# Taking the Mamba-2 step sizes out of the z product: 264 and 256 columns over three PSUM banks

**Profile.** How to read it: one execution, slowest core, us unless ns; L and a number is a source line. 1 busy time by engine, 2 the same in 40 slices (tenths; PEclk the granted TensorE clock), 3 DMA queues, 4 the chain that set the end, 5 groups by cost and what they waited for, 6 DMA issues and landing times.

```text
span 1031.5 us, 17892 instructions
## 1 busy us (share of the span) xinstructions
PE 935.3 (91%) x5984; PEld 805.4 (78%) x5984; DVE 821.9 (80%) x2135; ACT 574.2 (56%) x935; POOL 357.5 (35%) x349
## 2 busy tenths in 40 slices
...
GB/s 144 71 63 61 11 2 11 12 11 1 12 1 31 1 12 1 12 23 1 11 1 31 1 11 1 12 24 1 11 1 31 1 12 1 2 21 1 1 22 11
DMA packets 13845, 17.82 MB, mean 17 GB/s; under 512 B 1712, under 2 KB 10416, under 8 KB 13744
## 3 DMA queue, kind: packets, MB, share of 16 engines
...
q10 hardware_dynamic: 864, 0.03, 0.1%
...
## 4 chain that ended last, share of the span: by engine, by line
PE 80%; DVE 10%; ACT 5%; issue 4%; POOL 1%; DMA 0%; ACTq 0%; POOLq 0%; DVEq 0%
PE fb L1070 33%; PE db L1070 16%; PE mb L1070 14%; PE mb L1194 5%; PE mb L1203 3%; PE mb L1185 2%; DVE lmat L840 2%; PE mb L1209 1%; PE mb L1150 1%; ACT L691 1%; PE mb L1177 1%; DVE xc L866 1%; DVE stage L1033 1%; ACT xc L651 1%; PE mb L1112 1%
## 5 line engine op out<-in xcount | busy, mean ns | idle before, releaser
L562 POOL TENSOR_TENSOR hl<-hid,hl 128x512 fp32r<-128x512 f32 (+1 forms) x144 | 178.4, 1240 | 435.1 <-ACT hl L698 435.1
L1070 PE MATMUL fb<-x1t,wg 128*128 128x512 f32 (+1 forms) x864 | 216.5, 386 | 8.7 <-issue 4.6
L1070 PE MATMUL db<-wd,hl 128*128 128x256 f32 x1536 | 210.2, 286 | 3.6 <-POOL hl L562 3.6
L1070 PE MATMUL fb<-x1t,wu 128*128 128x512 f32 (+1 forms) x864 | 204.3, 372 | 3.2 <-ACT hid L691 2.4
L1070 PEld LDWEIGHTS db<-wd,hl 128*128 128x128 f32 x1536 | 192.1, 188 | 15.0 <-issue 8.4
L1070 PEld LDWEIGHTS fb<-x1t,wu 128*128 128x128 f32 x864 | 150.8, 189 | 36.9 <-ACT hid L691 6.6
L1070 PEld LDWEIGHTS fb<-x1t,wg 128*128 128x128 f32 x864 | 145.5, 189 | 41.9 <-issue 13.1
L974 DVE TENSOR_TENSOR hid<-fb,hid 128x512 f32<-128x512 f32 (+1 forms) x144 | 90.5, 628 | 67.0 <-PE fb L1070 62.4
L698 ACT ACTIVATE hl<-hid 128x512 fp32r<-128x512 f32 (+1 forms) x144 | 83.7, 581 | 96.2 <-DVE hid L974 73.1
L866 DVE SCALAR_TENSOR_TENSOR xc<-raw,cw,xc 128x256 f32<-128x256 f32 x288 | 118.8, 482 | 15.0 <-ACT xc L651 13.9
L691 ACT ACTIVATE hid<-fb 128x512 f32<-128x512 f32 (+1 forms) x144 | 78.8, 548 | 82.8 <-PE fb L1070 74.8
...
## 6 DMA issues: line engine op xcount, KB each, us to landing
...
cb<-in_conv_b ACTq DMA_DIRECT2D x1, 3.0 KB, 3.6
```

What stands on the lines that cost most here:

```text
L562: pool.tensor_tensor(hl[:, hs, n % 2, 1, :], hid[:, hs, n % 2, :], hl[:, hs, n % 2, 0, :].bitcast(F32), ALU.subtract).then_inc(s["lo"], 1)
L1070: last = pe.matmul(ps, lhs(a, k), rhs(b, k), start=start and n == 0, stop=stop and n == len(todo) - 1, skip_group_check=check)
```

**Timings so far.**

| what | value |
|---|---|
| median of 3 launches (lowest, highest) | 1031.8 us (1031.66, 1034.52) |
| the profiled execution's own time | 1033.27 us |
| its span in the profile | 1031.5 us |
| TensorE (PE) busy | 935.3 us, 91% |
| VectorE (DVE) busy | 821.9 us, 80% |
| ScalarE (ACT) busy | 574.2 us, 56% |
| GpSimd (POOL) busy | 357.5 us, 35% |
| mean granted TensorE clock | 0.966 of full speed |

**Task.**

```python
x = L0_attn_u                                   # (4, 1024, 256), float32
x = x + _layernorm(mamba2(_layernorm(x)))       # every _layernorm over the last axis, without weights
x = x + _layernorm(ffn(_layernorm(x)))          # NVFP4 weights, MLP_DIM = 2048, gated by a tanh gelu
...
zxbcdt = u @ in_proj_kernel                     # 256 -> 512 (z) + 768 (xBC) + 8 (dt)
z = zxbcdt[..., :D_INNER]
xBC = zxbcdt[..., D_INNER:D_INNER + CONV_DIM]
dt = zxbcdt[..., D_INNER + CONV_DIM:]
xBC = _causal_conv1d_silu(jnp.transpose(xBC, (0, 2, 1)), conv1d_weight, conv1d_bias)
...
dt = jax.nn.softplus(dt + dt_bias)
A = -jnp.exp(A_log)
...                                             # chunked scan over the sequence: Y_diag, states, Y_off
Y = Y + x.reshape(B_, nc, CHUNK, NHEADS, HEADDIM) * D[:, None]
y = Y.reshape(B_, L, D_INNER)
y = y * jax.nn.silu(z)
y = y * jax.lax.rsqrt(jnp.mean(y * y, axis=-1, keepdims=True) + EPS) * norm_weight
return y @ out_proj_kernel
```

**Patch.** The dt columns of the input projection are put behind the z columns, so that the weight tile holds z (0 to 511), dt (512 to 519) and xBC (from 520). The steps dt, dt_copy and dt_t are gone, and with them the selector and two small tiles. Each half block now has three z steps: z part 0 and part 1 each give one 128-token chunk the columns 256 to 519 (the second half of z and the 8 step sizes, 264 columns, one bank each), and part 2 gives both chunks the columns 0 to 255 (one bank). VectorE's dt_bias reads the step sizes from both banks with two small additions; ScalarE's gate is three silus instead of two, and the first two wait until dt_bias has read. The steps of all engines are listed in a new order; in the new order the two z parts come right after the first ip (the xBC product) of the half block.

```diff
--- before.py
+++ after.py
@@ -31,6 +31,7 @@
 HEADS, HD, DI, NSTATE, TAPS = 8, 64, 512, 128, 4
 CONV = DI + 2 * NSTATE
 ZX = 2 * DI + 2 * NSTATE + HEADS
+XBC = DI + HEADS
 MLP, SBLK = 2048, 32
 EPS = 1e-5
 BLK = 512
@@ -56,7 +57,7 @@
 
 
 
-MAMBA_BANKS = dict(xt=("xt",), dt=("dt",), dt_t=("dt_t",), cs=("cs",), ct=("ct",), seg=("seg",), ip=("ip",), z=("z",), gb=("gb",),
+MAMBA_BANKS = dict(xt=("xt",), cs=("cs",), ct=("ct",), seg=("seg",), ip=("ip",), z=("z",), gb=("gb",),
                    xtr=("xtr",), yo=("yo",), yd=("yd",), st=("st",), yt=("yt",), out=("out",))
 FFN_BANKS = dict(x1t=("x1t",), gu=("gate", "up"))
 
@@ -65,100 +66,91 @@
 
 ORDER = {
     "pe": """
-        gu:0< cs:0 gu:1< gu:2< dn:0< dn:1< ct:0 gu:3< seg:0 seg:1 seg:2 dn:2< xtr:0 gu:4< gb:0 seg:3 yo:0
-        gu:5< dn:3< yd:0 st:0 gu:6< yt:0 dn:4< xtr:1 out:0 yo:1 yd:1 dn:5< dn:6< st:1 xt:1 gu:7< yt:1 ip:3
-        gu:8< out:1 dn:7< ip:4 dt:1 gu:9< dt_t:1 gu:10< dn:8< ip:5 dn:9< z:2 cs:1 z:3 gu:11< ct:1 seg:4
-        seg:5 gu:12< seg:6 seg:7 gb:1 dn:10< yo:2 xtr:2 xt:0> gu:13< yd:2 st:2 dn:11< yt:2 dn:12< xtr:3
-        out:2 yo:3 yd:3 gu:14< st:3 dn:13< yt:3 gu:15< out:3 dn:14< x1t:0 dt:0> dn:15< ip:0> dt_t:0> ip:1>
-        ip:2> x1t:1 z:0> z:1>""",
+        gu:0< cs:0 gu:1< ct:0 gu:2< dn:0< dn:1< gu:3< seg:0 seg:1 seg:2 dn:2< xtr:0 gu:4< gb:0 yo:0 seg:3 gu:5<
+        dn:3< yd:0 st:0 gu:6< yt:0 xtr:1 dn:4< out:0 yo:1 yd:1 dn:5< st:1 xt:1 gu:7< yt:1 ip:3 gu:8< dn:6< out:1
+        z:3 z:4 dn:7< ip:4 gu:9< cs:1 ip:5 gu:10< z:5 ct:1 dn:8< seg:4 gu:11< seg:5 seg:6 dn:9< seg:7 gb:1
+        gu:12< dn:10< yo:2 xtr:2 xt:0> gu:13< yd:2 st:2 dn:11< yt:2 dn:12< xtr:3 out:2 yo:3 gu:14< yd:3 st:3
+        dn:13< yt:3 gu:15< x1t:0 out:3 z:0> z:1> dn:14< dn:15< ip:0> ip:1> z:2> x1t:1 ip:2>""",
     "act": """
-        silu:0 gelu:0< gelu:1< split:0< split:1< gelu:2< silu:1 gate:0 gate:1 split:2< silu:2 exps:0 gelu:3<
-        decay_matrix:0 decay_matrix:1 decay_matrix:2 split:3< gelu:4< decay_matrix:3 gb_copy:0 split:4<
-        gelu:5< square:0 split:5< yt_split:0 gelu:6< split:6< xn_split:1 square:1 gelu:7< yt_split:1
-        split:7< taps:3 gelu:8< silu:3 split:8< dt_copy:1 taps:4 gelu:9< gelu:10< split:9< dt_bias:1 taps:5
-        silu:4 gate:2 silu:5 gate:3 split:10< gelu:11< decay_matrix:4 exps:1 decay_matrix:5 decay_matrix:6
-        decay_matrix:7 gb_copy:1 split:11< gelu:12< split:12< gelu:13< xn_split:0> square:2 yt_split:2
-        split:13< gelu:14< square:3 yt_split:3 split:14< gelu:15< split:15< x1_split:0 dt_copy:0> taps:0>
-        dt_bias:0> x1_split:1 taps:1> taps:2>""",
+        silu:0 gelu:0< gelu:1< split:0< split:1< gelu:2< silu:1 split:2< gate:2 silu:2 gelu:3< decay_matrix:0
+        exps:0 decay_matrix:1 decay_matrix:2 split:3< gelu:4< decay_matrix:3 gb_copy:0 split:4< gelu:5< square:0
+        split:5< yt_split:0 gelu:6< split:6< xn_split:1 gelu:7< square:1 yt_split:1 split:7< taps:3 gelu:8<
+        split:8< silu:3 dt_bias:1 gate:3 gate:4 taps:4 gelu:9< gelu:10< split:9< taps:5 silu:4 gate:5 silu:5
+        split:10< gelu:11< decay_matrix:4 exps:1 split:11< decay_matrix:5 decay_matrix:6 decay_matrix:7
+        gb_copy:1 gelu:12< xn_split:0> split:12< gelu:13< yt_split:2 square:2 split:13< gelu:14< square:3
+        yt_split:3 gelu:15< split:14< split:15< gate:0> gate:1> x1_split:0 dt_bias:0> taps:0> taps:1> x1_split:1
+        taps:2>""",
     "dve": """
-        conv:1 inter:0< inter:1< decays:0 conv:2 inter:2< stats1:1 sums:0 decay_sums:0 decay_sums:1
-        decay_sums:2 xdt:0 inter:3< xn:1 decay_sums:3 gb_copy:0 decayed_products:0 yoff:0 inter:4<
-        decayed_products:1 ydiag:0 state:0 inter:5< yt_split:0 inter:6< xdt:1 stats2:0 yoff:1 ln2:0 state:1
-        ydiag:1 xn_split:1 x1n:0 inter:7< yt_split:1 conv:3 stats2:1 inter:8< ln2:1 conv:4 dt_bias:1
-        inter:9< inter:10< stats1:0> x1n:1 softplus:1 conv:5 decays:1 xn:0> sums:1 decay_sums:4 decay_sums:5
-        inter:11< decay_sums:6 decay_sums:7 gb_copy:1 decayed_products:2 xdt:2 yoff:2 inter:12<
-        decayed_products:3 inter:13< xn_split:0> ydiag:2 state:2 yt_split:2 xdt:3 stats2:2 yoff:3 ln2:2
-        ydiag:3 state:3 inter:14< yt_split:3 inter:15< stats2:3 x1n:2 ln2:3 fin:0< x1_split:0 x1n:3
-        dt_bias:0> conv:0> softplus:0> x1_split:1 ln4:0<""",
+        decays:0 inter:0< inter:1< conv:1 sums:0 inter:2< conv:2 decay_sums:0 decay_sums:1 inter:3< decay_sums:2
+        xdt:0 stats1:1 decay_sums:3 gb_copy:0 decayed_products:0 xn:1 yoff:0 inter:4< ydiag:0 inter:5< state:0
+        decayed_products:1 yt_split:0 inter:6< xdt:1 stats2:0 yoff:1 ln2:0 state:1 ydiag:1 xn_split:1 inter:7<
+        yt_split:1 conv:3 inter:8< x1n:0 stats2:1 dt_bias:1 ln2:1 softplus:1 conv:4 inter:9< decays:1 inter:10<
+        stats1:0> sums:1 conv:5 decay_sums:4 decay_sums:5 decay_sums:6 xn:0> inter:11< x1n:1 gb_copy:1
+        decay_sums:7 decayed_products:2 decayed_products:3 xdt:2 inter:12< yoff:2 inter:13< xn_split:0> ydiag:2
+        state:2 yt_split:2 xdt:3 stats2:2 yoff:3 ln2:2 inter:14< ydiag:3 state:3 yt_split:3 inter:15< x1n:2
+        stats2:3 dt_bias:0> ln2:3 fin:0< x1n:3 x1_split:0 conv:0> x1_split:1 softplus:0> ln4:0<""",
     "pool": """
-        split:0< split:1< split:2< stats1:1 xdt:0 split:3< yoff:0 split:4< split:5< split:6< stats2:0 xdt:1
-        yoff:1 ln2:0 split:7< stats2:1 split:8< ln2:1 split:9< stats1:0> split:10< split:11< xdt:2 yoff:2
-        split:12< split:13< xdt:3 stats2:2 yoff:3 ln2:2 split:14< split:15< stats2:3 ln2:3 fin:0<""",
+        split:0< split:1< split:2< xdt:0 stats1:1 split:3< yoff:0 split:4< split:5< split:6< stats2:0 xdt:1
+        yoff:1 ln2:0 split:7< split:8< stats2:1 ln2:1 split:9< stats1:0> split:10< split:11< xdt:2 yoff:2
+        split:12< split:13< stats2:2 xdt:3 yoff:3 ln2:2 split:14< split:15< stats2:3 ln2:3 fin:0<""",
...
@@ -178,9 +170,9 @@
 ORDER, FIRST, LAST = parse(ORDER), parse(FIRST), parse(LAST)
 
 
-PER_HALF = dict(stats1=1, xn=1, xt=1, xn_split=1, dt=1, dt_copy=1, dt_t=1, dt_bias=1, softplus=1, cs=1,
+PER_HALF = dict(stats1=1, xn=1, xt=1, xn_split=1, dt_bias=1, softplus=1, cs=1,
                 decays=1, ct=1, sums=1, exps=1,
-                seg=4, decay_sums=4, decay_matrix=4, ip=3, taps=3, conv=3, silu=3, z=2, gate=2, gb=1, gb_copy=1,
+                seg=4, decay_sums=4, decay_matrix=4, ip=3, taps=3, conv=3, silu=3, z=3, gate=3, gb=1, gb_copy=1,
                 decayed_products=2, xtr=2, xdt=2, yo=2, yoff=2, yd=2, st=2, state=2, ydiag=2, square=2, yt=2,
                 yt_split=2, out=2, stats2=2, ln2=2, x1n=2, x1t=1, x1_split=1)
 
...
@@ -360,9 +349,9 @@
         piece_lo = [sem(f"piece_lo{r}") for r in range(3)]
 
         per_block = dict(
-            var1=2, rstd1=2, xn=2, xt=2, xnt_hi=2, xnt=2, dt=2, dt_rows=2, dt_t=2, dt_read=2, spn=2, spe=2, softln=2, da=2,
+            var1=2, rstd1=2, xn=2, xt=2, xnt_hi=2, xnt=2, dt_read=2, spn=2, spe=2, softln=2, da=2,
             cs=2, ex=2, cs_read=2, t3=2, ct=2, ct_read=2, sums=2, seg=8, upto_s=8, lmat=8, ip=6, raw=6, tap=6, hin=6, conv=6, xc=6, hist=6,
-            z=4, sz=4, gb=2, gm=2, gbs=2, m=4, xtr=4, xdt=4, skip=4, xdd=4, yo=4, t1=4, yd=4, st=4,
+            z=6, sz=6, gb=2, gm=2, gbs=2, m=4, xtr=4, xdt=4, skip=4, xdd=4, yo=4, t1=4, yd=4, st=4,
             decayed=4, yskip=4, ydiag=4, state=4, y=4, yt=4, ssq=4, yt_hi=4, yts=4, out=4,
             var2=4, rstd2=4, attn=4, x1=4, var3=4, rstd3=4, x1n=4,
             x1t=2, x1t_hi=2, x1ts=2, gate=NT, up=NT, gelu=NT, inter=NT, hi=NT, lo=NT, down=NT,
@@ -384,7 +373,7 @@
 
 
         m_uses, f_uses = bank_uses(MAMBA_BANKS), bank_uses(FFN_BANKS)
-        read_by = dict(xt="xnt", dt="dt_rows", dt_t="dt_read", ip="tap", cs="cs_read", ct="ct_read", seg="upto_s", z="sz", gb="gbs",
+        read_by = dict(xt="xnt", ip="tap", cs="cs_read", ct="ct_read", seg="upto_s", z="sz", gb="gbs",
                        xtr="skip", yo="t1", yd="ydiag", st="state", yt="yts", out="attn",
                        x1t="x1ts", gate="gelu", up="inter")
         m_bank = {use[:2]: mb[n % 3] for n, use in enumerate(m_uses)}
...
@@ -595,8 +580,8 @@
             def wi_split(i, par, _):
                 for k in range(KD):
                     act.wait_ge(wi_loaded[k], 16)
-                act.activation(wi[:, 0, :, DI:DI + CONV], wi_raw[:, :, DI:DI + CONV], ACT.Copy).then_inc(wi_hi, 1)
-                act.activation(wdt[:, :, 0:HEADS], wi_raw[:, :, ZX - HEADS:], ACT.Copy).then_inc(wi_hi, 1)
+                act.activation(wi[:, 0, :, XBC:], wi_raw[:, :, DI:DI + CONV], ACT.Copy).then_inc(wi_hi, 1)
+                act.activation(wi[:, 0, :, DI:XBC], wi_raw[:, :, DI + CONV:], ACT.Copy).then_inc(wi_hi, 1)
 
             def wi_z(i, par, _):
                 act.activation(wi[:, 0, :, 0:DI], wi_raw[:, :, 0:DI], ACT.Copy).then_inc(wi_hi, 1)
@@ -622,10 +607,6 @@
                 act.activation(spe[:], spn[:], ACT.Exp).then_inc(s["spe"], 1)
                 act.wait_ge(s["spe"], count("spe", i, j))
```

(120 more changed lines are left out.)

24 lines of the change are left out of this document (6 added, 18 removed).

**After the run.** New time over old: 0.9973, so close to no change.

Over 14 runs of each on the same chips the changed kernel took 1030.51 us (median; 1028.31 to 1032.45) and the kernel before 1032.64 us (1031.55 to 1035.26). The ratio is 0.9973, 95% interval [0.9963, 0.9983]: 2.1 us less, a real but very small gain, where 18 us were forecast. 1030.5 us lies above the stated range of 1006 to 1024 us, and 0.27% less is under the 0.3% that the prediction called faster. The median before is 0.8 us above the 1031.8 us from which the forecast was reckoned. Executions of one kernel spread over 4 us, and the profile of the changed kernel is of one that took 1032.2 us, 1.6 above its median.

A forecast was written before the change was run, and what follows sets the result against it. TensorE was taken to bound 14 of 16 half blocks; net 20.7 us less work, of which 18.1 us act: 1031.8 - 18.1 - 1 (start) + 1 (new waits) = 1013.7 us, with 8 chances in 10 of 1006 to 1024 us.

The forecast's parts named there:

- what the removed groups have of busy time: TensorE, whole run: removing the dt product (7.1 + 6.6 us) and transposing dt_t (9.7 us) saves 23.4 us.
- a dearer z product: TensorE, z matmuls: 192 of 512 columns become 192 of 256 and 192 of 264, 54.3 us, 2.7 us more.
- the start gains 1 us: First 125 us: a shorter chain to the step sizes saves 1 us.
- the strongest counter-case: z banks held until VectorE adds bias: TensorE waits 2 us per half block, 32 us, about 1045 us; slower by over 0.3%: 0.06.
- 1 us for new waits: Re-ordered steps: new short waits cost 1 us, set against the start's gain of 1 us.

**Why the forecast of an 18 us gain met one of 2 us.**

The prediction said that the changed kernel saves on TensorE what the removed groups have of busy time, less a dearer z product, and that the start gains 1 us. Two of these steps failed. The removed work's busy time, 20.5 us over 14 half blocks, was taken as its cost, and put in twice it cost 12.7; this is the largest term. And the start was taken to hold no new wait, while a step that was moved to its front cost 5.5 us.

**The main cause: the removed work was priced at nearly twice what it costs.** The prediction took the busy time of the groups on TensorE that the change removes (the step-size product and its transposition), 7.1 + 6.6 + 9.7 = 23.4 us over 16 half blocks, for what their removal saves: 20.5 us over the 14 that are bound by TensorE. Each of these groups is a run of two to four matmuls, and the busy time of a short run holds the latency of its last matmul, during which the next group has already started. The timeline of the kernel before shows it:

```profile
378.34 0.40 PE L1101 MATMUL mb<-xnt,wdt 128*16 128x256 f32 x2
378.57 0.40 PE L1104 MATMUL mb<-xnt,wdt 128*8 128x256 f32 x2
378.81 1.56 PE L1070 MATMUL fb<-x1t,wg 128*128 128x512 f32 x6
...
381.70 0.61 PE L1112 MATMUL mb<-both,dt_rows 16*128 16x8 f32 x4
382.23 1.67 PE L1070 MATMUL fb<-x1t,wg 128*128 128x512 f32 x6
```

From its first start to the start of what follows, the dt product takes 378.81 - 378.34 = 0.47 us and not 0.40 + 0.40, and dt_t 382.23 - 381.70 = 0.53 us and not 0.61: 1.00 us per half block in place of 1.41 for these rows and 1.46 on average. With this work computed twice, the kernel before took 12.7 us more, of which 8.1 in the six whole blocks that lie between the second and the eighth block's first feed-forward matmul. There 8.1 less the 1.3 that the new z product costs more is 6.8 us, and the change gained 6.7 there (687.4 us against 694.1), where 15.5 had been forecast. That the two agree so closely is partly luck: work put in meets waits that were there, and work taken out leaves others. Busy time over count is no pitch for long runs either: 215.0 us over 1536 matmuls of the down projection is 140 ns, and from start to start they take 119.6. The Trainium skill, "Trainium Kernel Development and Optimization", Performance Expectations, calls matmul busy time a bad metric because matmuls are pipelined. It says so of the distance to roofline, and this case's runs agree for the price of a step: 20.5 us of busy time over 14 half blocks, 12.7 us of time.

**The second cause: a step that the re-ordering moved to the front of the start.** The prediction counted 1 us of gain in the start, for a shorter chain to the step sizes, and held that the rest of the start was hidden behind VectorE. It did not look at what VectorE itself was given. The change puts the making of the decay rates (an exponential of eight values and a negation) first on ScalarE and second on VectorE, where it waits for the last of six small loads. VectorE sat idle for 6.5 us before it; before the change the only idle time at that place was 0.8 us. With that one step put back in its old place, the kernel took 1025.1 us instead of 1030.5. VectorE is the busy engine of the first 125 us (105.1 us), and here what delayed it at 5 us delayed all that follows. The Trainium skill, "Perfetto Trace Analysis", Optimization Strategy, says that a kernel can have several regimes in which the most-contended engine changes; the trace agrees, with VectorE busy for 105.1 of the first 125 us and TensorE for 804.9 of the next 825.

**The z product was priced nearly rightly.** The prediction turned its matmuls of 512 columns into twice as many of 256 and 264 and forecast 2.7 us more of group busy time in all; 2.0 were measured (53.6 against 51.6). From start to start, a half block's z takes 1.46 + 1.42 = 2.88 us in the changed kernel and took 1.39 + 1.46 = 2.85 in one half block of the kernel before. Over the six whole blocks, with the intervals that a wait lengthened left out, it is 34.5 us against 33.3 (34.54 and 33.28). The changed kernel, and then the kernel before:

```profile
378.04 1.63 PE L1059 MATMUL mb<-wi,xnt 128*128 128x264 f32 x12
379.50 1.60 PE L1059 MATMUL db<-wd,hl 128*128 128x256 f32 x12
...
389.86 1.58 PE L1059 MATMUL mb<-wi,xnt 128*128 128x256 f32 x12
391.28 0.18 PE L1106 MATMUL mb<-pick,t 96*128 96x16 bf16 x1
```

```profile
389.39 1.55 PE L1070 MATMUL mb<-wi,xnt 128*128 128x512 f32 x6
390.78 0.38 PE L1134 MATMUL mb<-upto,da 128*96 128x128 f32 x2
390.92 1.62 PE L1070 MATMUL mb<-wi,xnt 128*128 128x512 f32 x6
392.38 1.56 PE L1070 MATMUL fb<-x1t,wg 128*128 128x512 f32 x6
```

**Removing three small tiles changed the pitch of untouched matmuls.** The prediction took all other work to cost what it did. The 1536 matmuls of the down projection, which the diff does not touch, went from 210.2 to 215.0 us of busy time. With unused tiles in the place of the removed ones they took 211.2 us. The kernel took 1.5 us less with them, and 2.5 us less where the decay rates had been put back too. That these microseconds come from the addresses is not shown: the six whole blocks hardly changed (686.9 against 687.4 us, and 687.2 against 687.1), and in the stretch after them, where the difference lies, TensorE's granted clock dropped in the profiles without the unused tiles (to 0.72 from 985 to 990 us in the changed kernel, 1.00 with them).

**The new waits are single ones under 2 us, and not where the strongest counter-case had them.** That case was that TensorE would wait 2 us per half block because VectorE must add the bias before the z banks come free. In the waits of TensorE from 125 to 950 us after, no line stands for a bank that ScalarE's silu of z (ACT sz) has yet to read; in the start there is one, of 2.4 us, once (us in total, times, longest):

```profile
PE fb L1059 <- ACT hid L679: 4.8, 14, 1.2
PE fb L1059 <- issue: 3.6, 2, 1.8
PE mb L1152 <- DVE lmat L829: 3.3, 7, 0.7
PE db L1059 <- POOL hl L547: 2.0, 2, 1.3
PE fb L1059 <- DVE x1t L957: 1.8, 4, 0.5
PE mb L1059 <- DVE xb L936: 1.7, 2, 1.1
PE mb L1106 <- DVE t L808: 1.6, 1, 1.6
PE mb L1116 <- DVE ct_ L814: 0.5, 1, 0.5
PE mb L1184 <- DVE yg L908: 0.3, 1, 0.3
PE fb L1059 <- DVE hid L963: 0.2, 1, 0.2
```

The wait of the x transposes (L1152) for a bank that VectorE's decay sums (L829) still read is new, once per block. The wait for the GELU (ACT hid) doubled, from 2.4 us before. But the waits of 4.2 us that the z product had before, for ScalarE's first convolution tap (ACT xc L651, which reads the xBC product out of its bank), are gone. In all, TensorE was idle for 20.1 of these 825 us (busy 804.9) and for 15.2 before (busy 809.8), where the prediction set 1 us for new waits in the whole run.

**The sum.** Forecast and result differ by 1030.5 - 1013.7 = 16.8 us. The median before had moved by 0.8 (1032.6 instead of 1031.8). The start made 5.5. The price made 6.9: the measured 12.7 less the 1.5 that z costs more over 14 half blocks (34.54 - 33.28 us over twelve of them, scaled) is 11.2, and 18.1 had been forecast. The kernels with the old addresses took 1.5 to 2.5 less. The 1 to 2 us that are left could be the new waits, but no experiment took these waits away: that part is not shown. The split itself is loose by some microseconds: with the price scaled from the six whole blocks (9.5 instead of 12.7) the price made 10.1 us, and less than 1 us is left for addresses and waits together.

With rates and addresses put right the kernel took 1022.6 us, 10.1 less than before, against the 11.2 that the corrected price gives. That these are so close is partly luck. By the profiles the start up to the first block's mark gained 2.9 us (112.7 against 115.6), where 1 was forecast, the next stretch 2.6 (91.3 against 93.9), and the six whole blocks 6.9, where the corrected price gives 9.6; after the eighth mark it lost 1.7.
